# Cross-attention of a fused decoder layer: a new order of TensorE's steps and joined half sums on GpSimd

### Which function is being tuned?

```python
lat = layer_norm(latents, ln_lat_g, ln_lat_b)
ctx = layer_norm(context, ln_ctx_g, ln_ctx_b)
q = (lat @ Wq)                 # 16 heads of 64
k, v = jnp.split(ctx @ Wkv, 2, axis=-1)
k = apply_rope(k, cos, sin)
attn = jnp.clip(jnp.einsum('bhnd,bhsd->bhns', q, k) * DHEAD ** -0.5, -11.0, 11.0)
attn = softmax(attn, axis=-1)
out = jnp.einsum('bhns,bhsd->bhnd', attn, v)
return out.reshape(b, n, INNER) @ Wo + bo
```

### What was edited?

TensorE's order in the loop becomes: queries of groups 2 and 3 in steps 2 and 4, behind the values; denominators of groups 0 and 1 in steps 3 and 5, behind the scores, those of group 2 at the end of step 6; output products in steps 4, 6 and 8, behind the values. For the first two groups (`JOINED = 2`) GpSimd adds `xs_b` onto `xs`, and the denominators read only the joined sums. The late value tile goes ahead of the first queries, into bank 5, which the first scores use as well. GpSimd's last two key sums of group 1 move behind the power of the latent norm and behind the sums of group 2. The second apply of the first layer norm on VectorE moves from step 6 to step 4.

```diff
--- before.py
+++ after.py
@@ -264,8 +264,8 @@
     l_T, l_act, l_res, m_x1b = sems("l_T l_act l_res m_x1b")
     x_whi, x_wlo, x_ones, x_kv, x_kvout, x_kprod, x_pt, x_ksum = sems(
         "x_whi x_wlo x_ones x_kv x_kvout x_kprod x_pt x_ksum")
-    x_Q, x_qT, x_S, x_exp, x_clip, x_s2, x_O, x_D, x_rd, x_on, x_Y = sems(
-        "x_Q x_qT x_S x_exp x_clip x_s2 x_O x_D x_rd x_on x_Y")
+    x_Q, x_qT, x_S, x_exp, x_clip, x_s2, x_s1, x_O, x_D, x_rd, x_on, x_Y = sems(
+        "x_Q x_qT x_S x_exp x_clip x_s2 x_s1 x_O x_D x_rd x_on x_Y")
     f_wq, f_qb, f_lb, f_T, f_act, f_QK, f_V, f_hid, f_std, f_zero, f_vsb, m2_x2b = sems(
         "f_wq f_qb f_lb f_T f_act f_QK f_V f_hid f_std f_zero f_vsb m2_x2b")
     g_S, g_max, g_exp, g_rd, g_prob, g_PT, g_pTa, g_pTv, g_O, g_oT, g_Y = sems(
@@ -279,7 +279,7 @@
     KV = [("key", 0, 0), ("key", 0, 1), ("key", 1, 0), ("key", 1, 1), ("value", 0, 0), ("value", 0, 1),
           ("value", 0, 2), ("key", 2, 0), ("value", 0, 3), ("key", 2, 1), ("value", 1, 0), ("value", 1, 1),
           ("key", 3, 0), ("value", 1, 2), ("key", 3, 1), ("value", 1, 3)]
-    KV_BANK = [2] * 7 + [7, 0, 1, 2, 0, 7, 0, 2, 0]
+    KV_BANK = [2] * 7 + [7, 0, 1, 2, 0, 7, 0, 2, 5]
 
 
     KV_MID = {8: 6, 9: 8}
@@ -295,8 +295,17 @@
 
 
     POOL_ROPE = {4: ((0, 0), (0, 1)), 5: ((0, 2),), 6: ((0, 3), (0, 4)), 7: ((0, 5), (1, 0)), 8: ((1, 1),),
-                 9: ((1, 2), (1, 3)), 10: ((1, 4), (1, 5))}
+                 9: ((1, 2), (1, 3))}
     POOL_XW = {1: 0, 3: 1, 5: 2, 8: 3}
+
+    JOINED = 2
+
+
+    SUM_ORDER = (0, 2, 1, 3)
+
+    def rotated(n):
+
+        return 2 * SUM_ORDER.index(n) + 2
 
     def out_bank(n):
 
@@ -393,8 +402,6 @@
             def kv_tile(j):
 
                 pe.wait_ge(c_lo, 1)
-                if j in KV_LATE:
-                    pe.wait_ge(x_qT, 2)
                 ws = kv_columns(j)
                 pe.wait_ge(x_wlo, XW_CHUNKS.index(ws.start // 512 * 512) + 1)
                 earlier = [i for i in range(j) if KV_BANK[i] == KV_BANK[j]]
@@ -404,6 +411,8 @@
                     pe.wait_ge(a_vsb, 4)
                 elif KV_BANK[j] in (QK, QK + 1):
                     pe.wait_ge(a_rot, AH - 1 + KV_BANK[j] - QK)
+                elif KV_BANK[j] == PT:
+                    pe.wait_ge(a_pT, AH)
                 if KV[j][0] == "key":
                     mm3(pe, bank(KV_BANK[j]), xw_hi[:, ws], xw_lo[:, ws], cT_hi[:], cT_lo[:]).then_inc(x_kv, 1)
                 else:
@@ -489,13 +498,15 @@
                 pe.wait_ge(ln_1.out, t + 1)
                 last = pe.transpose(PS[:, QB, t * P:(t + 1) * P], norm[:, t, :], ident)
             last.then_inc(l_T, 1)
+            for j in KV_LATE:
+                kv_tile(j)
 
             def queries(n):
 
                 pe.wait_ge(l_act, 1)
                 pe.wait_ge(in_late, LATE)
                 wait(pe, x_qT, 2 * n)
-                wait(pe, x_rd, n - 1)
+                wait(pe, x_rd, n - 2)
                 for part in range(2):
                     w = (2 * n + part) * P
                     b, c = query_place(n, part)
@@ -507,9 +518,10 @@
             def scores(s):
 
                 n, j = s // 2, s % 2
-                pe.wait_ge(x_ksum, 2 * n + 2)
+                pe.wait_ge(x_ksum, rotated(n))
                 if s == 0:
                     pe.wait_ge(l_res, 1)
+                    drained(KV_LATE[0])
                 wait(pe, x_exp, 2 * s)
                 for c in range(2):
                     ks = slice((2 * j + c) * P, (2 * j + c + 1) * P)
@@ -525,13 +537,18 @@
             def denominators(n):
 
                 pe.wait_ge(x_ones, 1)
-                pe.wait_ge(x_qT, 2 * min(n + 1, XQ - 1) + 2)
+                pe.wait_ge(x_qT, 2 * min(n + 2, XQ - 1) + 2)
                 wait(pe, x_rd, n)
-                pe.wait_ge(x_s2, 4 * n + 2)
+                if n < JOINED:
+                    pe.wait_ge(x_s1, 2 * n + 2)
+                else:
+                    pe.wait_ge(x_s2, 4 * n + 2)
                 for i in range(4):
-                    pe.matmul(PS[32 * i:32 * i + 32, QB, 0:S], ones[:], xs[:, n % 2, i, :],
-                              start=True, stop=False, skip_group_check=True)
-                if n < XQ - 1:
+                    last = pe.matmul(PS[32 * i:32 * i + 32, QB, 0:S], ones[:], xs[:, n % 2, i, :],
+                                     start=True, stop=(n < JOINED), skip_group_check=True)
+                if n < JOINED:
+                    pass
+                elif n < XQ - 1:
                     pe.wait_ge(x_s2, 4 * n + 4)
                     for i in range(4):
                         last = pe.matmul(PS[32 * i:32 * i + 32, QB, 0:S], ones[:], xs_b[:, i, :],
@@ -576,19 +593,19 @@
                 if s < XS:
                     scores(s)
                 if s == 0:
-                    for j in KV_LATE:
-                        kv_tile(j)
                     queries(1)
-                if s % 2 == 1 and 1 < s // 2 + 1 < XQ:
-                    queries(s // 2 + 1)
+                if s in (3, 5):
+                    denominators((s - 3) // 2)
                 if s == XS:
                     denominators(XQ - 1)
                 if s > 0:
                     values(s - 1)
-                if s % 2 == 0 and 0 < s < XS:
-                    denominators(s // 2 - 1)
-                if s % 2 == 1 and s >= 3:
-                    outputs((s - 3) // 2)
+                if s % 2 == 0 and s >= 4:
+                    outputs(s // 2 - 2)
+                if s in (2, 4):
+                    queries(s // 2 + 1)
+                if s == XS - 2:
+                    denominators(XQ - 2)
             outputs(XQ - 1)
 
 
@@ -812,6 +829,8 @@
             act.wait_ge(l_T, 1)
             act.activation(lT[:], PS[:, QB, 0:S], ACT.Identity, bias=vec[:, V_LAT + 1:V_LAT + 2],
                            scale=vec[:, V_LAT:V_LAT + 1]).then_inc(l_act, 1)
+            for j in KV_LATE:
+                kv_out(j)
             queries_copy(0, slice(0, 1))
             queries_copy(0, slice(1, 2))
             for s in range(XS):
@@ -824,10 +843,8 @@
                                    PS[:, SB + 2 * m:SB + 2 * m + 2, :].rearrange("p a n -> p (a n)"),
                                    ACT.Exp, scale=XD ** -0.5).then_inc(x_exp, 1)
                 if s == 0:
-                    for j in KV_LATE:
-                        kv_out(j)
                     queries_copy(1, slice(0, 2))
-                if s % 2 == 1 and 1 < s // 2 + 1 < XQ:
+                if s in (2, 4):
                     queries_copy(s // 2 + 1, slice(0, 2))
 
 
@@ -918,7 +935,7 @@
                 dve.wait_ge(in_cs, 32)
                 raw = bank(KV_BANK[j])
                 dve.tensor_tensor(kT[:, n, part, :], raw, x_cos[:], ALU.mult)
-                wait(dve, x_ksum, 2 * n - 1 + part if n > 2 else 0)
+                wait(dve, x_ksum, rotated(2) - 1 + part if n > 2 else 0)
                 dve.tensor_tensor(k_t2[:, part, :], raw, x_sin[:], ALU.mult).then_inc(x_kprod, 1)
 
 
@@ -1009,7 +1026,7 @@
                     normalise((s - 3) // 2, 1)
                 for m in range(2):
                     clip(s, m)
-                if s == XS - 2:
+                if s == XS - 4:
                     ln2_apply(dve, ln_1, 1, resid, x1, NT, ln_1.first)
             normalise(XQ - 1, 2)
 
@@ -1185,10 +1202,14 @@
                 for n, part in POOL_ROPE.get(k, ()):
                     key_rope(n, part)
             ln2_rstd(pool, ln_1, 0)
-            for n in range(2, XQ):
-                pool.wait_ge(x_kprod, 2 * (n - 2) + 2)
-                for which in range(2):
-                    key_sums(n, which, k_t2)
+            pool.wait_ge(x_kprod, 2)
+            for which in range(2):
+                key_sums(2, which, k_t2)
+            for part in (4, 5):
+                key_rope(1, part)
+            pool.wait_ge(x_kprod, 4)
+            for which in range(2):
+                key_sums(3, which, k_t2)
 
 
             for s in range(XS - 1):
@@ -1201,6 +1222,12 @@
                     wait(pool, x_D, n - 1 + j)
                     to = xs[:, n % 2, hs, :] if j == 0 else xs_b[:, hs, :]
                     pool.tensor_tensor(to, xp[:, s % 2, hs, 0, :], xp[:, s % 2, hs, 1, :], ALU.add).then_inc(x_s2, 1)
+                if j == 1 and n < JOINED:
+                    for m in range(2):
+                        hs = slice(2 * m, 2 * m + 2)
+                        pool.wait_ge(x_s2, 2 * s + m + 1)
+                        pool.tensor_tensor(xs[:, n % 2, hs, :], xs[:, n % 2, hs, :], xs_b[:, hs, :], ALU.add)\
+                            .then_inc(x_s1, 1)
             pool.wait_ge(in_vec, 16)
             pool.wait_ge(in_late, LATE)
 
```

### What does the profiler show before the change?

The page is one execution under the profiler, slowest core; times in us unless marked ns, Lnnn a source line. Parts: engine busy times, 40 slices in busy tenths (PEclk is TensorE's granted clock), DMA queues, the critical chain, the costliest instruction groups (busy, mean ns, idle before and its releaser), DMA issues. The chain is left out here.

```text
span 153.0 us, 3169 instructions; the slowest of 8 cores (149.4 to 153.0 us)
## 1 busy us (share of the span) xinstructions
PE 131.3 (86%) x1206; PEld 96.0 (63%) x1206; DVE 92.9 (61%) x214; ACT 75.6 (49%) x189; POOL 68.3 (45%) x70
## 2 busy tenths in 40 slices
PE   6546878999999959999799799888898798899990
PEld 2135857998778728665575575455464566499980
DVE  1189089999968480665905905967469994353122
ACT  3125755866766431755605605500179984466550
POOL 2006634999999986456663463822400000120001
PEclk9997589999999995999999999999999999999999
DMA  5799995000000089950000000000000000000000
GB/s 89 210 296 326 336 338 176 4 4 0 0 0 4 6 282 288 307 221 4 0 2 4 0 4 0 0 4 0 0 0 2 4 0 6 0 0 0 4 0 17
DMA packets 4927, 11.25 MB, mean 74 GB/s; under 512 B 808, under 2 KB 1584, under 8 KB 4912
## 3 DMA queue, kind: packets, MB, share of 16 engines
q1 hardware_dynamic: 4624, 10.84, 22.6%
q10 hardware_dynamic: 288, 0.21, 0.9%
HBM read 10.98 MB, written 0.07 MB: 72 GB/s over the span
## 5 line engine op out<-in xcount | busy, mean ns | idle before, releaser
L993 DVE TENSOR_SCALAR arena_x<-arena_x 128x1024 f32<-128x1024 f32 x16 | 16.4, 1034 | 19.0 <-ACT arena_x L823 19.0
L823 ACT ACTIVATE arena_x<-PS 128x1024 f32<-128x1024 f32 x16 | 15.5, 1022 | 23.6 <-PE PS L520 23.6
L520 PE MATMUL PS<-qS,kT 32*128 32x256 f32 x256 | 17.7, 417 | 0.7 <-issue 0.6
L1175 POOL TENSOR_TENSOR arena_a<-arena_a 128x512 f32<-128x512 f32 x8 | 11.2, 1396 | 14.7 <-DVE arena_a L944 14.6
L520 PEld LDWEIGHTS PS<-qS,kT 32*128 32x128 f32 x256 | 14.0, 199 | 3.7 <-issue 3.1
L1203 POOL TENSOR_TENSOR xs<-arena_x 128x512 f32<-128x512 f32 x8 | 10.2, 1274 | 13.3 <-DVE arena_x L993 13.3
L557 PE MATMUL PS<-arena_x,xv 128*32 128x256 f32 x256 | 15.4, 382 | 0.0
L98 PE MATMUL PS<-idle 128*128 128x512 bf16 x40 | 11.7, 442 | 1.3 <-POOL idle L1162 1.3
L557 PEld LDWEIGHTS PS<-arena_x,xv 128*32 128x32 f32 x256 | 7.6, 109 | 6.6 <-issue 1.7
L886 ACT ACTIVATE k_t<-PS,arena_a 128x128 f32<-128x128 f32 x32 | 9.1, 365 | 5.0 <-PE PS L688 5.0
L944 DVE TENSOR_TENSOR arena_a<-PS,arena_a 64x512 f32<-64x512 f32 x16 | 11.0, 688 | 0.2
(11 more groups left out here) (189 smaller groups left out, 310.9 us busy)
## 6 DMA issues: line engine op xcount, KB each, us to landing
arena_a<-in_experts SPq DMA_DIRECT2D x8, 514.0 KB, 10.4
arena_a<-in_a_w SPq DMA_DIRECT2D x4, 256.0 KB, 7.8
arena_a<-in_a_wvo SPq DMA_DIRECT2D x2, 512.0 KB, 9.6
arena_x<-in_x_w SPq DMA_DIRECT2D x4, 256.0 KB, 9.5
xwq<-in_x_w SPq DMA_DIRECT2D x1, 512.0 KB
x_wo<-in_x_wo SPq DMA_DIRECT2D x1, 512.0 KB
f_wqk<-in_f_wqk SPq DMA_DIRECT2D x1, 512.0 KB
arena_a<-in_a_rope SPq DMA_DIRECT2D x1, 256.0 KB, 6.6
```

The lines of the kernel that those rows point to most:

```text
L520: last = pe.matmul(PS[:, SB + i, c * S:(c + 1) * S], kT[r, n, part, ks], qS[r, n % 2, part * S:(part + 1) * S], start=(part == 0), stop=(p ...
L823: act.activation(xp[:, s % 2, 2 * m:2 * m + 2, :, :].rearrange("p i c n -> p (i c n)"), PS[:, SB + 2 * m:SB + 2 * m + 2, :].rearrange("p a ...
L993: dve.tensor_scalar(p, p, CLIP_LO, CLIP_HI, ALU.max, ALU.min).then_inc(x_clip, 1)
L1175: pool.tensor_tensor(rot[:, k % 2, 0, :], rot[:, k % 2, 0, :], rot[:, k % 2, 1, :], ALU.add)\
```

### How fast was the old version?

| | |
|---|---|
| median of 3 runs | 154.69 us (154.31 to 155.68) |
| the profiled execution | 154.91 us |
| span of its slowest core (core 1) | 153.0 us |
| spans of all cores | 149.4 to 153.0 us |
| mean granted clock of the cores | 0.964 to 1.000 |
| TensorE busy on core 1 | 131.3 us (86%) |
| VectorE, ScalarE, GpSimd busy | 92.9, 75.6, 68.3 us |

### What happened to the run time?

The kernel now needs 4.3% less time.

The kernel with the change takes 148.47 us (median of 6 runs, 147.48 to 149.8); the kernel before, in the runs beside it and those shown above, 154.79 us. The ratio is 0.957, with a 95% interval of 0.952 to 0.962: 6.3 us less.

The account below looks back on a forecast made before the run. TensorE's program order was taken to bound the kernel, with scores waiting for the previous step's exponentials to empty their banks. Savings 0.85 + 0.4 + 2.4 + 1.5 = 5.15 us took 154.7 to 149.6 us, range 147.6 to 151.8.

Parts of the forecast that it names:

- Queries without a wait: Loop, odd steps: queries placed behind values need no running reciprocal, saving 0.87 us twice.
- Half the denominator passes: Loop: joined sums halve the denominator passes, 0.45 us less, twice, for 1.3 us of GpSimd per join off the path.
- Some loss at clips and short steps: Loop: some saving lost where short steps meet the 4.1 us return through exponentials or clips stand behind a normalisation; unsized.
- The tail: End of loop: moved layer-norm apply, output product 2 after the last values and earlier last denominators save 1.5 us.
- The earlier power: Entry: latent-norm power about 1.1 us earlier with two key sums behind it; first scores start about 0.85 us earlier.
- moving the tile away from behind the first scores gives nothing: Entry: taking the late value tile from there brings nothing more, since second scores wait for exponentials anyway.
- The clock of the first scores: Entry: a denser stretch may spare some of the 1.7 us the first scores lost at granted clock 0.54; counted 0.4.
- the loop's middle: From second to last scores: 2.4 us saved.
- The way to a slower kernel: Seven steps: GpSimd sums delay clips 1 us each, TensorE waits, entry gain lost; 156.7 us, slower given 0.02.

### Why was the prediction right, and where a term was mis-sized?

The prediction was 149.6 us with a range of 147.6 to 151.8; 148.47 us was measured. The main cause of the 6.3 us: in the loop TensorE's steps stood in an order in which it waited for reciprocals and clips. The loop's changes alone (the new order of TensorE's steps, the joined sums, the moved layer-norm apply) take 3.9 us off (150.83 us, ratio 0.975); in the traces it is 2.13 us between the second and the last scores and 1.87 us behind them. The other part is the entry: with the order of GpSimd's key sums alone changed the kernel took 151.86 us (ratio 0.983, 2.6 us less), because the first scores start 1.34 us earlier and run at the full clock.

- **Queries without a wait, said to save 0.87 us twice.** Right: the waits of 0.85 and 0.87 us for a reciprocal are gone, 1.72 us.
- **Half the denominator passes, said to save 0.45 us twice.** Right in kind, 0.81 us: without the joins the stretch from second to last scores took 30.49 us instead of 29.68. In the kernel's time the difference (148.66 us without joins) lies within the intervals. VectorE paid for it once: two clips beside the first joins took 3.50 us together, against 0.69 and 1.67 without. The Trainium skill, in "SBUF — State Buffer", under "Who interferes with whom", has VectorE's `tensor_scalar`, when it runs in a mode with two ports, contend with GpSimd for a shared pair of ports, where the second to issue blocks until the first is done; by that rule, the trace agrees: a clip takes 0.69 us alone and 1.67 us when it starts just behind the start of a 1.3 us GpSimd sum. Where both engines have several such operations in a row, both stretch, and each by less than the other's whole length: clips to 1.75 us each beside joins of 1.47 us each (a sum with no clip beside it takes 1.26). It stayed free here since the denominators stand ahead of the values and the clips had that time.
- **Some loss at clips and short steps.** Right, and a little more than the 0.24 us that the sum leaves for it (1.74 + 0.90 less 2.4): the values wait 0.20 and 0.19 us for clips behind a normalisation. Together 1.72 + 0.81 - 0.39 = 2.14 us, and the stretch fell by 2.13 (31.81 to 29.68); 2.4 had been predicted.
- **The tail, said to save 1.5 us.** It saved 1.87. With the layer-norm apply put back alone the tail was 10.90 us instead of 9.61: 1.29 us are the apply's, which VectorE did ahead of the third reciprocal and the last clips. The remaining 0.58 us (11.48 to 10.90) come with TensorE's new order. The step ahead of the last scores is longer in it (6.15 us instead of 4.67), so VectorE is through with that step's clips earlier, and the last clips end 6.03 us behind the start of the last scores instead of 6.76. That the output product no longer stands, waiting 1.26 us, ahead of the last denominators, as the prediction had it, is not shown to save time by itself: in the kernel before, that product and the first of the denominators were through at 101.72 us, and the last clips, for which the other denominators wait in any order, ended at 101.65.
- **The earlier power, said to bring the first scores forward by 0.85 us.** Mis-sized: it was 1.34. Counted from the residual addition ahead of the latent norm the power came 1.38 us earlier (1.39 us behind it instead of 2.77), not 1.1. The prediction took VectorE's input to the power to come when it did before, 1.65 us behind that addition, but it came 0.27 us sooner too: one of the small VectorE operations that make it took 0.41 to 0.49 us on all 24 cores profiled with a key sum beside it, and 0.17 us on all 40 without. And next to nothing of it was lost on the way to the scores (from the power's start 3.80 us, 3.76 before), where the sum had taken off 0.25. That moving the tile away from behind the first scores gives nothing was right: with and without its move, first to second scores took 4.10 us, set by the exponentials.
- **The clock of the first scores, counted as 0.4 of 1.7 us.** This is the term that was most mis-sized: 1.66 us on the slowest core, and 1.19 to 1.68 us on the five that fell. In the kernel before, TensorE idled 0.99 and 0.65 us within 2.2 us ahead of the first queries, and on five of eight cores the granted clock then fell to the lower level, 1.2 GHz of 2.4, for part of the next stretch (mean 0.54 on the slowest, where 32 matmuls took 3.67 us instead of 2.01). Filling these waits in the kernel before with matmuls on idle data, and nothing else, held it at 1.00 on all eight cores and took the kernel to 153.72 us (ratio 0.993). With the loop alone changed the drop was there on five of eight cores again. In no profile with the earlier power (five kernels, 40 cores) was there a drop, and in one of them 0.66 us of wait was left open. The Trainium skill, in "TensorE: Matmul & The Clock Gate", under "Part 1: The HAM clock gate", says that the gate is set by how busy TensorE has lately been; by that rule, the trace agrees, as the filled waits show.

Added up, the entry gave 3.0 us in these stretches where 1.25 had been counted, the tail 0.37 more than said, and the loop's middle 0.27 less: 7.0 us against 5.15. The time of the kernel was only 1.1 us off, since less than the 7.0 us reaches it.

The 7.0 us of saved stretches are 6.6 us of span and 6.3 us of median time. The time is that of the slowest core, and the cores reach the residual addition, where the changed part starts, up to 2.0 us apart in both kernels (48.80 to 50.79 before, 49.15 to 51.13 after). Before the change the drop of the clock came on top on some of them, so their spans lay 3.6 us apart (149.4 to 153.0), and 2.0 us after it (144.4 to 146.4). The drop costs the kernel its full length only where the core that arrives last is one that falls. In the profile with the loop alone changed it was not: the last to arrive (50.89) kept its clock and had a span of 147.5 us, and one that arrived at 50.64 and fell had 148.7 us, so without any drop the longest span would have been 1.2 us less. That fits the 1.1 us of the kernel with filled waits; how often which core falls was not counted. These 1.1 us and the 1.34 us of earlier start make 2.4 us, near the 2.6 us of the new order of key sums.

The way to a slower kernel, GpSimd's sums holding up clips by 1 us in each of seven steps with TensorE waiting for them, did not come: the joins stretched the clips of one step, by 1.14 us, and TensorE's 0.39 us of waits for clips are as long without the joins. The 156.7 us given for it do not follow from its terms either: 7.0 us lost and 2.4 + 1.5 us gained, with nothing at the entry, make 157.8.

### What carries over to other kernels?

Read what an in-order engine does between a short operation that others wait for and its ready input: here two sums of 1.3 us each stood before a power of 0.7 us, and moving them behind it gave 2.6 us (151.86 us, ratio 0.983), in part through the clock. Look at the input as well: an operation on a neighbouring engine may be slow only because of the work that you move. A gap in TensorE's work costs more than its length when the clock falls behind it, so price the large operation after the gap at both levels, on every core. When work is moved to an engine that has time, ask what it slows on its neighbour, and whether something waits for that: here the joins made two clips half as long again (3.50 us instead of 2.36) and nothing waited for those two, since the denominators were placed in that time.

### What was not expected of the hardware?

The same gaps at the same place led to a lower clock on some cores and not on others: in the kernel before five of eight cores fell and three did not (core 2 idled 1.06 and 0.66 us there and kept 1.00), and with the loop alone changed again five of eight. Why these cores and not the others stays open. Closing the first gap alone was enough on all eight cores of the one profile taken of it. A key sum of GpSimd also slowed a VectorE operation on only two numbers in each partition, from 0.17 us to 0.41 to 0.49. And GpSimd's own sums stretch when clips run beside them: two in a row took 2.52 us where no clip ran, but 3.35 us (85.57 to 88.92) beside clips that ended at 86.09 and started at 87.08 and 88.00. The order in which the two engines get the ports was not tested.
